# Feed-forward down projection fed group by group into four banks, with a ring of four for gate and up, and one square moved in the mixer

### What does this kernel compute?

```python
x = L0_attn_u                                   # 1 x 2048 x 512
x = x + mixer(layernorm(x))                     # in_proj, conv, chunked scan, gate, rms norm, out_proj
# feed-forward: I = 1408 hidden columns = 11 groups of 128
w_gu, w_down = dequant_fp4(gate_up), dequant_fp4(down)
gate_up = einsum('bsh,oh->bso', layernorm(x), w_gu)
h = silu(gate_up[..., :I]) * gate_up[..., I:]
y = einsum('bsi,hi->bsh', h, w_down)
x = x + y / sqrt(mean(y * y, axis=-1) + 1e-6)
```

### Which lines change?

In the mixer, ScalarE does the last square of a step ahead of two silus, two convolution inputs and a state copy instead of behind them (it is behind the first gate copy), and TensorE does one more projection tile before `square_sums`. In the feed-forward block:

- the down units run group by group over the four tiles, into four banks, four half groups behind the fills and so in the same block; after the last fill eight units are left;
- the ring of `fill` has four banks, and the transposes of the next block take banks of that ring in turn and no longer one of their own;
- the low half of a transposed tile is made in the same group as its transposes, in VectorE's last slot;
- squares and copies out of the down banks stand at groups 1 and 2 of the next block, two tiles each; the output of block i-1 is made in block i, and the down weights are unpacked one group earlier.

```diff
@@ mixer, TensorE
-                for k in [first[2]] + second:
+                for k in [first[2]] + second + third[:1]:
                     tile(s + 1, k)
 ...
             square_sums(s, proj)
             if proj:
-                for k in third + IN_TAIL[0:3]:
+                for k in third[1:] + IN_TAIL[0:3]:
@@ mixer, ScalarE
                 gate_in(s + 1, other, 10 - NCONV)
+            squares(s, par, 3)
+            if proj:
                 silu(s + 1, other, 0)
                 conv_in(s + 1, 5)
                 state(s, 3)
                 silu(s + 1, other, 2)
                 conv_in(s + 1, 6)
-            squares(s, par, 3)
-            if proj:
                 silu(s + 1, other, 3)
@@ feed-forward
-QB = 5
+QB = 4
+DOWN_LAG = 4
+DOWN_UNITS = [0, 2, 2, 3, 3, 2]
+def banks_released():
+    freed = []
+    for G in range(NBF * GT):
+        i, g = G // GT, G % GT
+        for f in range(8 * G, 8 * G + 8):
+            freed.append(("odd" if f % 2 else "even", f // 2 + 1))
+        if i + 1 < NBF and 6 <= g < 6 + NTF:
+            freed.append(("low", (i + 1) * NTF + g - 6 + 1))
+    return freed
+def ring_use(G, j):
+    i, g = G // GT, G % GT
+    turned = min(i, NBF - 1) * NTF + (min(max(g - 6, 0), NTF) if i + 1 < NBF else 0)
+    return 8 * G + turned + j
+def down_units(slot):
+    i, r = max(slot - DOWN_LAG, 0) // (2 * GT), max(slot - DOWN_LAG, 0) % (2 * GT)
+    done = lambda n: sum(DOWN_UNITS[:n]) + 2 * max(n - len(DOWN_UNITS), 0)
+    return [(i, u) for u in range(done(r), done(r + 1))] if slot >= DOWN_LAG and i < NBF else []
@@ TensorE
+        def bank_free(use):
+            if use >= QB:
+                kind, count = released[use - QB]
+                pe.wait_ge({"even": s_eva, "odd": s_evd, "low": s_tl}[kind], count)
 ...
-        def down(i, u, out):
-            t, g = u // GT, u % GT
+        def down(i, u):
+            g, t = u // NTF, u % NTF
 ...
             if g == 0:
-                reached(pe, s_q, 2 * (i * NTF + t - 1))
+                reached(pe, s_q, 2 * ((i - 1) * NTF + t + 1))
 ...
-                        if i > 0:
-                            for u in range(4 * g + 2 * gu, 4 * g + 2 * gu + 2):
-                                down(i - 1, u, pD[u // GT % 2])
-                    if i + 1 < NBF and 6 <= g < 6 + NTF:
+                    if gu == 1 and i + 1 < NBF and 6 <= g < 6 + NTF:
                         transposes(i + 1, g - 6)
-            pe.wait_ge(s_eva, 4 * NG)
-            pe.wait_ge(s_evd, 4 * NG)
-            for u in range(NTF * GT):
-                down(NBF - 1, u, pEnd[u // GT])
+                    for block, u in down_units(2 * G + gu):
+                        down(block, u)
+            for slot in range(2 * NG, 2 * NG + DOWN_LAG):
+                for block, u in down_units(slot):
+                    down(block, u)
@@ ScalarE
+                if i + 1 < NBF and 6 <= g < 6 + NTF:
+                    xt_hi(i + 1, g - 6)
                 if i == 0:
                     for n in DOWN_AT[g]:
                         w_hi(n)
-                if i + 1 < NBF and 6 <= g < 6 + NTF:
-                    xt_hi(i + 1, g - 6)
-                if i > 0 and g in (3, 6, 9):
-                    squares(i - 1, g // 3 - 1, pD[(g // 3 - 1) % 2])
-                    down_out(i - 1, g // 3 - 1, pD[(g // 3 - 1) % 2])
-                if i > 1 and g == 0:
-                    squares(i - 2, NTF - 1, pD[1])
-                    down_out(i - 2, NTF - 1, pD[1])
+                if i > 0 and g in (1, 2):
+                    for t in range(2 * g - 2, 2 * g):
+                        squares(i - 1, t, pD[t])
+                        down_out(i - 1, t, pD[t])
@@ VectorE
-            if 7 <= g and slot == 0:
-                xt_lo(i, g - 7)
+            if 6 <= g < 6 + NTF and slot == 4:
+                xt_lo(i, g - 6)
 ...
-            if i > 1:
-                block_out(i - 2, g, slot)
+            if i > 0:
+                block_out(i - 1, g, slot)
 ...
-            rms_var(NBF - 2)
-            for n in range(1, NNEWTON):
-                newton(s_rq, rq, NBF - 2, n)
-            for t in range(NTF):
-                out(NBF - 2, t)
@@ order of the down weights
-DOWN_AT = [[], [], [0], [1], [2], [3], [4], [5], [6], [7, 8], [9, 10]]
+DOWN_AT = [[], [0], [1], [2], [3], [4], [5], [6], [7], [8], [9, 10]]
```

More of the change, by code:

```diff
@@ L1238, in ffn @@
     last = sb("f_last_rms", [P, 2, NTF])
[L1239 to L1244, removed]
+    pD = [bank("f_pD0"), bank("f_pD1")]
+    pQ = [bank("f_pQ0"), bank("f_pQ1"), bank("f_pQ2")]
+    pD = pD + [bank("f_pD2")]
+    pQ = pQ + [bank("f_pQ3")]
+    pD = pD + [bank("f_pD3")]
+    pT0 = [pQ[2], pQ[0], pQ[1], pQ[3]]
+    released = banks_released()
     NG = NBF * GT
@@ L1319, in tensor @@
     def tensor(pe):
+        def bank_free(use):
+            if use >= QB:
+                kind, count = released[use - QB]
+                pe.wait_ge({"even": s_eva, "odd": s_evd, "low": s_tl}[kind], count)
         def transposes(i, t):
             pe.wait_ge(s_xn, i * NTF + t + 1)
+            bank = pT0[t]
             if i > 0:
-                pe.wait_ge(s_tl, i * NTF + t)
-            bank = pT if i > 0 else pT0[t]
+                use = ring_use((i - 1) * GT + 6 + t, 8)
+                bank_free(use)
+                bank = pQ[use % QB]
             for k in range(KD):
@@ L1327, in transposes, with fill @@
             ins.then_inc(s_tp, 1)
[L1329 to L1332, removed]
+        def fill(G, gu, k):
+            i, g = G // GT, G % GT
+            use = ring_use(G, 4 * gu + k)
+            bank_free(use)
             w = wv[:, k, g * GC + gu * P:g * GC + gu * P + P]
-            nc.tensor.matmul(pQ[f % QB][:, :], w, xt_h[i % 2][:, k, :], start=True, stop=False)
-            nc.tensor.matmul(pQ[f % QB][:, :], w, xt_l[i % 2][:, k, :], start=False, stop=True).then_inc(s_fill, 1)
-        def down(i, u, out):
-            t, g = u // GT, u % GT
+            nc.tensor.matmul(pQ[use % QB][:, :], w, xt_h[i % 2][:, k, :], start=True, stop=False)
+            nc.tensor.matmul(pQ[use % QB][:, :], w, xt_l[i % 2][:, k, :], start=False, stop=True).then_inc(s_fill, 1)
+        def down(i, u):
+            g, t = u // NTF, u % NTF
             ts = slice(t * P, (t + 1) * P)
@@ L1344, in down @@
             if g == 0:
-                reached(pe, s_q, 2 * (i * NTF + t - 1))
-            nc.tensor.matmul(out[:, :], h_h[i % 2][:, g, ts], wd_h[:, g, :], start=g == 0, stop=False)
-            nc.tensor.matmul(out[:, :], h_l[i % 2][:, g, ts], wd_h[:, g, :], start=False, stop=False)
-            ins = nc.tensor.matmul(out[:, :], h_h[i % 2][:, g, ts], wd_l[:, g, :], start=False, stop=g == GT - 1)
+                reached(pe, s_q, 2 * ((i - 1) * NTF + t + 1))
+            nc.tensor.matmul(pD[t][:, :], h_h[i % 2][:, g, ts], wd_h[:, g, :], start=g == 0, stop=False)
+            nc.tensor.matmul(pD[t][:, :], h_l[i % 2][:, g, ts], wd_h[:, g, :], start=False, stop=False)
+            ins = nc.tensor.matmul(pD[t][:, :], h_h[i % 2][:, g, ts], wd_l[:, g, :], start=False, stop=g == GT - 1)
             if g == GT - 1:
@@ L1358, in body @@
             pe.wait_ge(s_wv, 1)
[L1359 to L1364, removed]
-                        if i > 0:
-                            for u in range(4 * g + 2 * gu, 4 * g + 2 * gu + 2):
-                                down(i - 1, u, pD[u // GT % 2])
-                    if i + 1 < NBF and 6 <= g < 6 + NTF:
-                        transposes(i + 1, g - 6)
-            pe.wait_ge(s_eva, 4 * NG)
-            pe.wait_ge(s_evd, 4 * NG)
-            for u in range(NTF * GT):
-                down(NBF - 1, u, pEnd[u // GT])
+            for G in range(NG):
+                i, g = G // GT, G % GT
+                if g == 0:
+                    pe.wait_ge(s_tl, (i + 1) * NTF)
+                for gu in range(2):
+                    for k in range(KD):
+                        fill(G, gu, k)
+                    if gu == 1 and i + 1 < NBF and 6 <= g < 6 + NTF:
+                        transposes(i + 1, g - 6)
+                    for block, u in down_units(2 * G + gu):
[3 more added lines that the diff above has]
+                    down(block, u)
         return head, body
@@ L1379, in even @@
             act.wait_ge(s_fill, f + 1)
-            act.activation((part_a, part_b)[n][:, gu, G % 2, :], pQ[f % QB][:, :], ACT.Copy,
+            bank = pQ[ring_use(G, 4 * gu + 2 * n) % QB]
+            act.activation((part_a, part_b)[n][:, gu, G % 2, :], bank[:, :], ACT.Copy,
                            scale=gsc[:, g, gu, 2 * n:2 * n + 1]).then_inc(s_eva, 1)
@@ L1392, in xt_hi @@
             act.wait_ge(s_tp, i * NTF + t + 1)
-            bank = pT if i > 0 else pT0[t]
+            bank = pQ[ring_use((i - 1) * GT + 6 + t, 8) % QB] if i > 0 else pT0[t]
             act.activation(xt_h[i % 2][:, :, t * P:(t + 1) * P], bank[:, :].rearrange("p (k n) -> p k n", k=KD),
@@ L1429, in body @@
                         w_hi(n)
```

(21 more changed lines are left out.)

### What does the profiler show before the change?

The page is one execution under the profiler, slowest core; times in us unless marked ns, Lnnn a source line. Parts: engine busy times, 40 slices in busy tenths (PEclk is TensorE's granted clock), DMA queues, the critical chain, the costliest instruction groups (busy, mean ns, idle before and its releaser), DMA issues.

```text
span 865.0 us, 13737 instructions
## 1 busy us (share of the span) xinstructions
PE 724.8 (84%) x4972; PEld 424.9 (49%) x4972; DVE 685.6 (79%) x1272; ACT 537.3 (62%) x1065; POOL 300.2 (35%) x285
## 2 busy tenths in 40 slices
PE   1257879989899799798997957666699999999997
PEld 0146556665575566655755733222244444444443
DVE  5486988979979889799788788799887577875761
ACT  3675657757857677677576642455666676676651
POOL 6002221202203213022022141367776556566540
PEclk9988989989999999999999986889899999999999
DMA  8202310110121101101111141300000000010011
GB/s 326 71 6 58 80 26 26 50 28 24 52 49 50 28 25 50 27 25 51 27 42 35 50 144 55 121 0 2 0 1 1 1 1 0 1 49 1 1 73 73
DMA packets 16419, 37.46 MB, mean 43 GB/s; under 512 B 3616, under 2 KB 3808, under 8 KB 15328
## 3 DMA queue, kind: packets, MB, share of 16 engines
q1 hardware_dynamic: 16352, 36.59, 14.3%
HBM read 27.41 MB, written 9.18 MB: 42 GB/s over the span
## 4 chain that ended last, share of the span: by engine, by line
PE 59%; DVE 17%; ACT 11%; issue 10%; POOL 2%; DVEq 0%; ACTq 0%; DMA 0%; POOLq 0%
PE pA L328 8%; PE pA L329 7%; PE pA L330 7%; PE f_pQ L1334 7%; PE f_pQ L1335 7%; PE f_pD L1346 4%; PE f_pD L1347 4%; PE f_pD L1348 4%; PE pY L399 3%; PE pS L407 3%; DVE late L945 2%; DVE xs L928 2%; POOL late L768 1%; ACT decay L592 1%; ACT L592 1%
## 5 line engine op out<-in xcount | busy, mean ns | idle before, releaser
L328 PE MATMUL pA<-m_xt_h,early_w_in_h 128*128 128x259 f16 x576 | 167.7, 291 | 39.4 <-DVE early_w_in_l L1085 23.2
L329 PE MATMUL pA<-m_xt_l,early_w_in_h 128*128 128x259 f16 x576 | 166.4, 289 | 0.0
L330 PE MATMUL pA<-m_xt_h,early_w_in_l 128*128 128x259 f16 x576 | 166.3, 289 | 0.0
L1453 POOL TENSOR_TENSOR f_parts_a<-f_parts_a,f_parts_b 128x512 f32<-128x512 f32 x88 | 114.9, 1305 | 118.5 <-DVE f_parts_b L1520 118.5
L768 POOL TENSOR_TENSOR late<-late 128x256 f32<-128x256 f32 (+2 forms) x96 | 69.8, 727 | 191.8 <-ACT late L617 186.7
L880 DVE SCALAR_TENSOR_TENSOR acc<-raw,conv_w,acc 128x256 f32<-128x256 f32 x216 | 108.6, 539 | 23.9 <-ACT raw L550 21.5
L1520 DVE SCALAR_TENSOR_TENSOR f_parts_a<-f_pQ,early_gsc,f_parts_a 128x512 f32<-128x512 f32 x88 | 65.8, 747 | 50.1 <-ACT f_parts_a L1380 40.9
L1380 ACT ACTIVATE f_parts_a<-f_pQ,early_gsc 128x512 f32<-128x512 f32 x88 | 60.4, 687 | 71.7 <-PE f_pQ L1335 71.1
L1334 PE MATMUL f_pQ<-early_w_in_l,early_word 128*128 128x512 f16 x176 | 71.9, 409 | 30.1 <-DVE f_parts_b L1520 14.2
L328 PEld LDWEIGHTS pA<-m_xt_h,early_w_in_h 128*128 128x128 f16 x576 | 60.0, 104 | 71.2 <-DVE early_w_in_l L1085 23.6
L548 ACT ACTIVATE acc<-pA,conv_b,conv_w 128x256 f32<-128x256 f32 x72 | 40.5, 563 | 50.2 <-PE pA L330 48.6
(11 more groups left out here) (215 smaller groups left out, 1565.1 us busy)
## 6 DMA issues: line engine op xcount, KB each, us to landing
late<-in_w_in SPq DMA_DIRECT2D x4, 1152.0 KB, 14.2
early_reused<-in_u SPq DMA_DIRECT2D x8, 512.0 KB, 3.7
seg_r<-seg_scratch SPq DMA_DIRECT2D x16, 256.0 KB, 5.1
late<-in_u SPq DMA_DIRECT2D x8, 512.0 KB, 3.9
x_scratch<-late SPq DMA_DIRECT2D x8, 512.0 KB, 2.7
out<-f_o SPq DMA_DIRECT2D x3, 1024.0 KB, 4.3
decay<-in_w_out SPq DMA_DIRECT2D x1, 2048.0 KB, 9.2
early_w_in_h<-x_scratch SPq DMA_DIRECT2D x2, 1024.0 KB, 6.0
```

Of the source, the lines that this page charges most:

```text
L328: nc.tensor.matmul(out, a_h, b_h, start=start, stop=False)
L329: nc.tensor.matmul(out, a_h, b_l, start=False, stop=False)
L330: return nc.tensor.matmul(out, a_l, b_h, start=False, stop=stop)
L1453: pool.tensor_tensor(a, a, part_b[:, gu, G % 2, :], ALU.add).then_inc(s_c, 1)
```

### How fast was the old version?

| what | value |
|---|---|
| median of 3 runs | 866.32 us (865.42 to 868.95) |
| the profiled execution's own time | 866.77 us |
| span of its profile | 865.0 us |
| TensorE busy, share of the span | 724.8 us (84%) |
| VectorE busy | 685.6 us (79%) |
| ScalarE busy | 537.3 us (62%) |
| GpSimd busy | 300.2 us (35%) |
| chain that ended last: TensorE / VectorE / ScalarE / issue | 59% / 17% / 11% / 10% |

### What was predicted before the run?

The prediction took TensorE to be without gaps in feed-forward blocks 1 to 3 and VectorE near its limit in block 0. Its sum was 866.3 - 21 (tail) + 5 (block 0) + 2 (blocks 1 to 3) = 852.3 us, range 843 to 861.

### Did it help?

New time over old: 0.9646, so faster.

| | before | after |
|---|---|---|
| median | 866.82 us (865.42 to 868.95, 4 runs) | 835.88 us (834.76 to 838.89, 4 runs) |
| the profiled execution's own time, and its span | 866.77, 865.0 us | 835.95, 834.2 us |
| ratio after to before | | 0.9646, 95% interval 0.9614 to 0.9679 |

The account below looks back on a forecast made before the run.

Parts of the forecast that it names:

- The square moved in the mixer changes only an order: Mixer: moving the last square changes an order and no work; 0 within 2 us.
- The tail: Behind the last fill: only 8 down units are left there; gain of 23.1 - 2 = 21 us.
- estimated at 7.6: Tail: 7.6 us from the last fill to the last down matmul, where it was about 30.7.
- charged with 2: Tail's end: four tiles end within 2 us, so squares and outputs queue up; 2 us more.
- Block 0: Feed-forward block 0: VectorE near its limit, down units between fills, ring of four; 0.5 us a group, 5 us lost.
- Blocks 1 to 3: Feed-forward blocks 1 to 3: bunched copies out of down banks and transposes in the ring cost short stalls, 2 us in all.
- the feed-forward sum: Feed-forward part: tail gain of 21 us less charges of 5 and 2 us; 14 us of gain.
- the two charges: Feed-forward blocks ahead of the tail: 5 us lost in block 0 and 2 us in blocks 1 to 3.

### Why the time fell twice as far as predicted

The main cause of the measured outcome is the square moved in the mixer. Moved alone, with everything else as before, it takes the kernel from 866.97 to 836.22 us, 30.8 us, as much as the full change (866.82 to 835.88 us). The feed-forward edits alone leave the time where it was: 866.67 us, ratio 0.9999, interval 0.9987 to 1.0011. Faster was forecast, and faster it became, but by luck: the feed-forward part, which was to bring the gain, brought none, and a term set at nothing brought nearly all of it.

**The step that failed: "The square moved in the mixer changes only an order, 0 within 2 us."** The only reason given was that an order changes and no work. But an order decides what is waited for. In each of 7 steps ScalarE did the last square late, in six of them 6 us after its input was ready and 4 in the first; GpSimd's sums of 1.9 us hung on it, and TensorE stood idle for 3.7 us ahead of the matmuls that need the sums. Behind that idle stretch TensorE ran at half clock for some 3.4 us (longer in the first two steps), its matmuls 0.22 us apart instead of 0.11. The move ends both:

- *The clock.* With 28 extra matmuls in the idle stretch, of no use to the result, the square sums come as late as before, the granted clock stays at 1.00, and the kernel takes 12.3 us less (866.97 to 854.65 us), a mean of 1.76 us in each of 7 steps. The Trainium skill, in "TensorE: Matmul & The Clock Gate", section "Terms", puts the penalty at the time spent at the lower clock times the share of pulses held back, here a half. By that rule, with the 3.4 us that a step of before spends at half clock (a window of 4.70 us at a mean granted clock of 0.64), it is an estimated 1.7 us a step, and the run agrees. The same page of the Trainium skill, section "HAM oscillation — how this bites in real kernels", tells of a matmul kernel in which a wait for a transfer in every pass of the loop brings the clock down again each time. This trace agrees, with a wait for GpSimd in 7 steps of the mixer.
- *The wait.* The other 18.5 us (30.8 - 12.3), 2.6 us a step. The wait of 3.67 us goes, and waits for ScalarE's copies come, one longer by 0.52 us and a new one of 0.78: 2.4 us net by the rows.

The change also moves one projection tile ahead of the square sums, and the forecast had no term for it. With the tile moved alone the kernel takes 844.78 us, 22.2 us less: the idle time falls from 3.67 to 2.15 us in two pieces, and the clock stays up. It isn't needed beside the square: both together took 838.05 us, where the square alone took 836.22.

The wait could have been seen. The costliest groups of the page before don't list the square sums, since four tiny matmuls hardly cost busy time, but the list of waits of any step in the mixer puts their wait for GpSimd at about 3.7 us a step, the largest that TensorE has. The rows on which the forecast rests are all of the feed-forward stretch, where most of the diff was. GpSimd's idle time ahead of its sums, waiting for ScalarE's squares, would have told little by itself: it was 186.7 us before and still 157.4 after, when TensorE no longer waited for these sums.

**The tail: forecast 21 us, measured 19.1.** This was the mechanism forecast, and nearly the size: from the end of the last fill to the end 35.5 us before, 16.4 after. The last down units waited for the last hidden group, and ScalarE took the four tiles one after the other. The last down matmul ended 9.0 us behind the last fill (estimated at 7.6), and from there to the end it took 7.2 us where it was 4.5, so 2.7 us more (charged with 2). ScalarE's table load of 1.28 us is part of that queue now; before, it stood at 839.8 us, 20 us ahead of the last down matmul's end.

**Block 0: charged with 5 us, measured 9.2** (8.1 with the feed-forward edits alone). The down units (one tile's product with one hidden group) put into its holes wait for what a busy block makes late: TensorE waited 10.8 us in this block for the low halves of the down weights from GpSimd, which before nobody needed until a block later. Whether that is the whole of it wasn't tried.

**Blocks 1 to 3: charged with 2 us, measured 7.4** (9.1 with the feed-forward edits alone). TensorE's own waits in this stretch grew from 0.4 to 6.8 us. By the trace 3.5 of them are waits for banks in the two groups of each block where the squares and copies out of the down banks now stand, 1.95 is one more wait for the down weights in the first group of block 1, and 0.9 are waits for transposed tiles, whose banks are now in the ring of four. With the squares and copies cut to one column in the first three blocks the stretch is 2.9 us shorter by the traces (the whole kernel 833.24 us against 835.88, not clear of the noise). Whether a ring of five would take the other waits away wasn't tried.

So the feed-forward sum, 14 us of gain, came out as nothing in the medians with these edits alone, and as 2 us, within the noise, on top of the mixer's. The step that failed there is the two charges, 7 us forecast and 16.6 measured (9.2 + 7.4), with a tail 2 us smaller.

### What carries over to other kernels?

An instruction that moves in the order of one engine is worth what hangs on it elsewhere: follow its result to the engine that sets the pace, and look there for a wait that repeats in every step, before pricing the move at nothing. Such a wait can cost more than its length, since TensorE's clock may fall behind it, as it did here; here filling it in part with real work already kept the clock up. Work moved into an engine's holes fits only if what it reads is ready there too: the tail won here, 19 us, was given back in the blocks ahead of it.

### What did the runs show of the hardware?

- Taking away a wait of 3.67 us made a step 4.2 us shorter (57.95 to 53.78 us), although 1.3 us of other waits came in its place: about 1.76 us of it was the clock, by the run with extra matmuls.
- An idle stretch of 3.67 to 3.78 us was followed by half clock in each of the 7 steps of before, in the last five of them 1.1 to 1.3 us after TensorE had begun again, in the first two at once. Two idle stretches of 1.11 and 1.04 us, 1.5 us of work apart, were not: the granted clock stayed at 1.00.
- More work made the kernel faster: about 3.1 us of matmuls of no use in each of 7 steps brought 12.3 us.
